# Row buffers for 32 groups, the padding written between row loads, and 79 deliveries a phase

### Which function is being tuned?

```python
x = layernorm(x + attn(x))                       # softmax(q k^T / sqrt(128)) v, then the output projection
probs = softmax(x @ Wr + br)
w, idx = top_k(probs, 2);  w = w / sum(w)
h = gelu(layernorm_e(x @ W1[e] + b1[e], g1[e], be1[e]))
y = sum over the two chosen e of w_e * (h @ W2[e] + b2[e])
out = layernorm(x + y)
```

### What does the change do?

There are 32 row buffers in place of 12. SyncE loads eight groups of phase one, then the other twelve, with a quarter of the phase-two padding (four experts) after each of groups 8, 9, 10 and 11; before, all four quarters followed group 11. Phase two's 20 groups of rows are loaded right behind, without regard to a lead over the partial rows, and in phase two SyncE loads partial rows alone. The last tile of each phase, the 80th, is no longer delivered: 16 experts' counts that sum to 8192 fill at most 79 tiles.

```diff
-    ROW_BUFFERS, OUT_BUFFERS, PARTIAL_BUFFERS = 12, 3, 4
+    ROW_BUFFERS, OUT_BUFFERS, PARTIAL_BUFFERS = 32, 3, 4
...
+        def delivered_tiles(g):
+
+            return CHUNK - 1 if g % PHASE == PHASE - 1 else CHUNK
+
...
         def await_delivery(engine, g):
-            engine.wait_ge(delivered[g % OUT_BUFFERS], 16 * CHUNK * (g // OUT_BUFFERS + 1))
+            engine.wait_ge(delivered[g % OUT_BUFFERS],
+                           16 * sum(delivered_tiles(i) for i in range(g % OUT_BUFFERS, g + 1, OUT_BUFFERS)))
...
-            LEAD = 7
+
+            FIRST = 8
             await_scattered(0)
-            for g in range(ROW_BUFFERS):
+            for g in range(FIRST):
                 rows(g)
-            pads(1, range(0, E, 4))
-            for g in range(ROW_BUFFERS, PHASE):
+            for g in range(FIRST, PHASE):
                 rows(g)
+                if 4 * (g - FIRST) < E:
+                    pads(1, [4 * (g - FIRST)])
             await_scattered(1)
-            for g in range(PHASE, PHASE + LEAD):
+            for g in range(PHASE, GROUPS):
                 rows(g)
             sp.wait_ge(part_pad_in, 16 * E)
             for g in range(PHASE - OUT_BUFFERS, PHASE):
                 await_delivery(sp, g)
             for g in range(PHASE, GROUPS):
                 partial_rows(g)
-                if within(g + LEAD):
-                    rows(g + LEAD)
             for g in range(GROUPS - OUT_BUFFERS, GROUPS):
                 await_delivery(sp, g)
...
-                for t in range(CHUNK):
+                for t in range(delivered_tiles(g)):
                     index = rows[:, t, column:column + 1].bitcast(U32)
```

More of the change, by code:

```diff
@@ L64, in post_ln_moe_layer @@
     GROUPS = 2 * PHASE
-    ROW_BUFFERS, OUT_BUFFERS, PARTIAL_BUFFERS = 12, 3, 4
+    ROW_BUFFERS, OUT_BUFFERS, PARTIAL_BUFFERS = 32, 3, 4
     PLACE, TOKEN, GATE = D, D + 1, D + 2
-    assert CHUNK * PHASE <= P and 2 * E <= P and PHASE > ROW_BUFFERS
+    assert CHUNK * PHASE <= P and 2 * E <= P and GROUPS > ROW_BUFFERS > PHASE
     with ExitStack() as ctx, ExitStack() as late:
```

### Where does the old version spend its time?

One profiled execution on the slowest core, in us unless ns is written; L12 is line 12 of the kernel. 1 busy time (PEld: TensorE's weight loads), 2 busy tenths in 40 slices (PEclk: granted clock), 3 DMA queues, 4 the chain that ended last, 5 costly groups with the idle time before them and its releaser, 6 DMA issues.

```text
span 587.0 us, 12439 instructions
## 1 busy us (share of the span) xinstructions
PE 499.6 (85%) x3019; PEld 388.7 (66%) x3019; DVE 432.7 (74%) x2069; ACT 357.8 (61%) x868; POOL 354.9 (60%) x450
## 2 busy tenths in 40 slices
PE   8999999999999999999984579959998368888740
PEld 5877777777777778777763257747876256666530
DVE  5879788778887788888876357747877188888970
ACT  3757987567665766657652046646776257877740
POOL 1011157576566665766777776775777347767775
PEclk9999999999999999999997699989999769898855
DMA  5900000011001100010000565555431145555310
GB/s 171 276 12 1 1 18 30 29 37 33 20 24 39 38 25 23 29 39 32 29 29 29 138 150 141 152 149 139 110 95 52 41 127 148 139 147 144 107 45 0
DMA packets 54677, 43.85 MB, mean 75 GB/s; under 512 B 10825, under 2 KB 48409, under 8 KB 54608
## 3 DMA queue, kind: packets, MB, share of 16 engines
q1 hardware_dynamic: 44240, 25.44, 16.8%
q0 software_dynamic: 9216, 17.07, 8.9%
q10 hardware_dynamic: 1152, 0.54, 0.4%
HBM read 22.73 MB, written 22.35 MB: 77 GB/s over the span
## 4 chain that ended last, share of the span: by engine, by line
PE 52%; DVE 12%; SPq 11%; issue 10%; POOL 8%; DMA 3%; ACT 3%; POOLq 0%; ACTq 0%; DVEq 0%
PE value_sum L599 9%; PE turned L579 9%; POOL partial_rows L486 5%; SPq L346 5%; PE scores L499 5%; PE scores L501 4%; PE scores L500 4%; SPq L353 4%; PE work L608 2%; PE value_sum L501 2%; PE value_sum L499 2%; PE value_sum L500 2%; SPq L338 2%; DVE raw_max L1053 2%; DVE row_out L1339 2%
## 5 line engine op out<-in xcount | busy, mean ns | idle before, releaser
L446 POOL DMA_INDIRECT routed_rows<-x,place x128 | 125.7, 982 | 46.8 <-issue 33.7
L486 POOL DMA_INDIRECT out_dram<-row_out,row_in x80 | 78.7, 984 | 42.2 <-issue 25.1
L486 POOL DMA_INDIRECT partial_rows<-row_out,row_in x80 | 78.8, 984 | 31.0 <-issue 22.5
L1053 DVE TENSOR_REDUCE raw_max<-scores 128x1 f32<-128x1024 f32 x64 | 78.2, 1221 | 15.5 <-PE scores L501 14.9
L943 ACT ACTIVATE actT<-turned,g_cols 128x128 f32<-128x128 f32 x160 | 60.4, 457 | 41.6 <-PE turned L755 41.6
L825 ACT ACTIVATE probs<-scores,minus_max 128x1024 f32<-128x1024 f32 x64 | 72.1, 1127 | 9.6 <-DVE minus_max L1055 9.6
L579 PE MATMUL turned<-ident,probs 128*128 128x128 f32 x512 | 67.1, 274 | 2.7 <-ACT probs L825 2.5
L836 ACT COPY pT<-turned 128x512 f32<-128x512 f32 x64 | 37.4, 585 | 45.0 <-PE turned L579 45.0
L579 PEld LDWEIGHTS turned<-ident,probs 128*128 128x128 f32 x512 | 58.2, 141 | 10.0 <-ACT probs L825 5.1
L599 PE MATMUL value_sum<-pT,x_tok 128*128 128x512 f32 x128 | 60.2, 594 | 0.0
L499 PE MATMUL scores<-xT_hi,qT_hi 128*128 128x512 f32 x128 | 55.3, 432 | 0.2 <-DVE xT_lo L1005 0.2
(11 more groups left out here) (225 smaller groups left out, 1145.1 us busy)
## 6 DMA issues: line engine op xcount, KB each, us to landing
row_in<-routed_rows SPq DMA_DIRECT2D x160, 66.0 KB
partial_in<-partial_rows SPq DMA_DIRECT2D x80, 64.0 KB
x_tok<-in_L_attn_x_dram SPq DMA_DIRECT2D x8, 512.0 KB, 4.6
routed_rows<-x,place POOLq DMA_INDIRECT x128, 2.4
routed_rows<-pad_row SPq DMA_DIRECT2D x24, 66.0 KB
partial_rows<-row_out,row_in POOLq DMA_INDIRECT x80
out_dram<-row_out,row_in POOLq DMA_INDIRECT x80
partial_rows<-pad_row SPq DMA_DIRECT2D x16, 64.0 KB
```

Of the source, the lines that this page charges most:

```text
L446: pool.indirect_dma_start(routed[s], bass.IndirectOffsetOnAxis(ap=place[rows_buffer(C)][:, t, s:s + 1], axis=0), x1[rows_buffer(C)][:, t, ...
L486: pool.indirect_dma_start(target, bass.IndirectOffsetOnAxis(ap=index, axis=0), row_out[g % OUT_BUFFERS][:, t, :], None, bounds_check=size ...
L1053: then(dve.tensor_reduce(raw_max[:, b:b + 1], scores[b][:], AX.XY, ALU.max, negate=True))
```

### How long did it take before?

| | |
|---|---|
| median time | 589.81 us (589.0 to 590.73) |
| profiled execution | 588.84 us, span 587.0 us |
| busy: TensorE, VectorE, ScalarE, GpSimd | 499.6, 432.7, 357.8, 354.9 us |
| L486, deliveries to partial rows (x80) | 78.8 us, 984 ns each, 31.0 us idle before them |
| L486, deliveries to the output (x80) | 78.7 us, 984 ns each, 42.2 us idle before them |
| DMA engines' busy share at 400 to 420, 440 to 460, 480 to 500 us | 0.53, 0.14, 0.54 |

### Did it help?

Faster: a run takes 0.69% less time than it did.

The changed kernel takes 585.68 us (median of 4 runs, 585.59 to 586.48) against 589.96 us before (4 runs): 4.3 us less, ratio 0.9931, 95% interval 0.9914 to 0.9948. The profiled execution took 585.74 us with a span of 583.9 us. That of before was 588.84 us, 1.1 us under its own median, so the two traces show 3.1 us of the 4.3.

What follows compares the result with a forecast made beforehand. GpSimd, at one delivery every 1.29 us, was taken to bound both phases. Terms 1.3 + 3.5 + 0.6 + 1.3 (last delivery saved) - 0.5 = 6.2 us, from 589.8 to 583.5 us, range 580.5 to 587.0.

Steps and rivals of the forecast that it cites:

- Phase one saves one delivery, 1.3 us.: End of phase one: the idle time before 400.03 us stays, so only one left-out GpSimd delivery is gained, 1.3 us.
- I charge 0.5 us: Phase boundary: 27 row groups after group 12 keep SyncE until 458 to 464 us before partial rows, a 0.5 us loss.
- Some 3.5 of the 3.9 us back: Phase two: surplus from partial rows sharing SyncE's queue with row loads; moving those loads away returns some 3.5 us.
- The first delivery comes perhaps 0.6 us earlier: Start of phase two: group 21's partial rows follow directly on group 20's, bringing the first delivery perhaps 0.6 us earlier.
- This stall stays: Phase one: TensorE's 5.8 us wait for row group 12, behind GpSimd's idle 4.55 us, stays; group 12 lands about as before.
- The rival: SyncE before phase two: 27 groups issue at 3.48 us, partial rows start some 22 us late, about 605 us; slower: 0.05.

### Why was the prediction right or wrong?

The forecast was 583.5 us, faster; measured were 585.68 us, 4.3 us less than 589.96 and not 6.2. The direction and the bound (GpSimd, one delivery every 1.29 us in both phases) were right; two gains were put too large and one loss too small, and the cause given for phase two's idle time is not borne out.

**The main cause.** GpSimd's stream of deliveries got shorter, and SyncE's loads took part of that back where the phases meet. In the traces before and after, phase one's last delivery ends 0.55 us earlier, partial rows start 1.33 us later after it, the first output delivery follows them 0.65 us sooner, and phase two's deliveries take 3.15 us less, 1.29 us of it the delivery left out. By the medians, 79 deliveries a phase put alone into the old kernel gave 585.87 us (3.8 us less), the changed kernel with all 80 gave 585.98 us (3.3 us less), and both together gave 4.3 us less, each with an interval of 1.0 to 1.4 us either way. They do not add. One reason is read from the traces: in the changed kernel SyncE issues 28 row groups in 74.06 us without a pause and is through at 463.41 us, so phase two's partial rows start 3.11 us after GpSimd's last delivery instruction of phase one, in place of 1.78 us, and a delivery saved in phase one ends in part in that wait. With the last three row groups loaded later, SyncE was free and the distance was 1.78 us again. That can hide one delivery at most, some 1.3 us; the parts overlap by 2.8 us, and where the rest goes is not shown.

**"Phase one saves one delivery, 1.3 us."** 0.55 us came. From the 33rd delivery on phase one ran 1.17 us shorter, about the delivery left out, but the 33rd itself came 0.62 us later (400.65 against 400.03 us). In the old kernel with 79 deliveries phase one's last delivery ended 1.22 us earlier.

**"I charge 0.5 us" for SyncE's late loads.** The estimate of 458 to 464 us for their end held, at its late end: 2.65 us a group, 463.41 us. The cost was 1.33 us (3.11 less 1.78), so that with the 0.55 us above partial rows started 0.78 us later than before (464.16 against 463.38). DMA engines were busy 0.55 to 0.59 of the time there (400 to 460 us), so it was the issuing, not the moving, that ran out. The Trainium skill, "DMA: Bandwidth & Descriptors", section "Rules for kernel authors", says that spreading DMAs over issuing engines brings no bandwidth and only saves sequencer issue time; that is what was short here, but no run here moved loads to another engine.

**"Some 3.5 of the 3.9 us back" in phase two.** This is the step that failed most: the forecast put all of phase two's idle time beyond 1.29 us a delivery down to partial rows that share SyncE's queue with row loads. 1.9 us came back (3.9 to 2.0 us), and the runs do not bear that reason out: with the row loads put back between the partial rows, but 32 buffers kept, VectorE waited for partial rows again (5.7 us after the first wait), and the idle time stayed at 2.1 us. Half of the 3.9 us was never such a wait: the pause before the 114th delivery, inside a group, was 2.18 us against the usual 0.30 us. It went to 0.81 us after the change, which is 1.4 of the 1.9 us and, for the forecast, luck; pauses before four groups from 502 to 519 us (1.5 us beyond the usual) went too; and the pause before the third group of phase two grew from 0.92 to 1.94 us, which took 1.0 us back. The same 1.94 or 1.95 us stands in all six further kernels, in the old one with the deliveries alone and in the changed one with all 80, so no one part of the change can be its cause in all of them. It lies where TensorE's granted clock is low after its 9.3 us wait for phase two's first sums: 0.59 at 460 to 480 us (0.57 before) and 0.90 at 480 to 500 us (1.00 before), with eight products at 2.08 us in place of 1.16 us. That the clock causes the pause was not tried.

**"The first delivery comes perhaps 0.6 us earlier"** once partial rows start: right, 11.37 us in place of 12.02 us (475.53 less 464.16; 475.40 less 463.38). It is 11.35 to 11.48 us in all five kernels whose first partial rows follow each other, and 12.02 to 12.13 us in the three that load rows between them.

**"This stall stays", since the same loads and writes stand ahead of group 12.** The premise held (group 12 issued at 389.35 us, 388.24 before). GpSimd's idle 4.55 us in phase one did not show, since the first delivery came 3.43 us later, so the deliveries were no longer ahead of the rows; but the end of phase one gained nothing by that, as the 33rd delivery shows. The late start was not the doing of the changed loads: in the old kernel with 79 deliveries, whose loads are the old ones, the first delivery was at 357.34 us and the stall was missing too. The 33rd delivery starts at 399.49 to 400.65 us in seven of the eight profiles, whether the first was at 354.30 or at 357.96 us, and at 398.02 us in the eighth. With the padding in one block again the time was the same, 585.79 us.

**The rival** that was named, 3.48 us a row group and 605 us, did not happen: a group took 2.65 us, and phase one's deliveries kept their 1.29 us. The 3.48 us had been waits for buffers: with the rows interleaved as before but 32 buffers, the same 60 loads took 40.37 us in place of 52.18 us.

Open: where the 2.8 us of overlap between the two halves of the change go beyond the 1.3 us at the boundary; what makes the pause before the 114th delivery; and what freeing SyncE is worth by the clock. Three kernels free it: against its own partner the one with rows interleaved is 0.6 us faster, the one with three groups held back 2.8 us, and the same with 80 deliveries 0.2 us. In the second the traces put 2.82 us into phase one, ahead of any difference between the programs, so its 2.8 us are probably in part luck.

### What carries over to other kernels?

When work is moved ahead of a boundary to free a queue behind it, add up that queue's whole issue time up to the boundary: 28 groups at 2.65 us ended 1.3 us too late, and with three groups held back that 1.3 us was gone. Two savings ahead of the same wait need not add (3.8 and 3.3 us alone, 4.3 us together): find which engine ends that wait after the change, not before. Before a pause is put down to a wait, look whether the program waits there at all: the longest one in phase two's deliveries, 2.18 us, lay where it does not. Leave out work that is known to do nothing on the engine that sets the end: the 80th delivery of a phase, which places no token, took GpSimd 1.29 us like any other. And where executions of one kernel differ by more than the effect looked for, check that two traces agree up to the place where their programs part: here they differed by 2.82 us ahead of it.

### What did the runs show of the hardware that was not expected?

The start of phase one varies from execution to execution by more than most of the effects looked for: its first delivery was at 354.30 to 357.96 us in the eight profiles, whose kernels all load the first eight row groups alike. TensorE's granted clock goes with it, though not in strict order (1.00 at 354.30 us, 0.89 at 355.65, 0.77 at 356.46, 0.66 at 356.50, 0.68 to 0.71 in the four from 357.34 us on). From 335 to 350 us, before and after (busy us of each engine, granted clock, DMA share, GB/s):

```profile
335.00:350.00 15.00, 11.05 (x72) 7.24 (x70) 6.53 (x41) 4.73 (x12) 11.34 (x13) 1.00 0.59 142
```

```profile
335.00:350.00 15.00, 12.40 (x54) 7.92 (x52) 4.69 (x29) 1.83 (x4) 11.34 (x13) 0.69 0.62 142
```

and TensorE's first row transposes and products of phase one, after:

```profile
340.06 0.63 PE L736 MATMUL scores<-ident,row_in 128*128 128x128 f32 x4 [2.59 <-DMA row_in<-routed_rows]
...
342.09 2.08 PE L745 MATMUL scores<-weights,inT 128*128 x8
```

Before, TensorE had waited 1.76 us for the first rows and eight products took 1.16 us, at the 2.4 GHz level; after, it waited 2.59 us, the clock fell to the 1.2 GHz level behind the first transposes, and eight products took 2.08 us. Less than 1 us more of waiting became 3.4 us at the first delivery, together with rows that were issued 1.5 us later; by the 33rd delivery 0.62 us of it was left (400.03 and 400.65 us). The old kernel with 79 deliveries had a clock of 0.68 in this stretch, where the kernel before, with the same program up to there, had 1.00. The Trainium skill, "TensorE: Matmul & The Clock Gate", section "What's actually happening", says of the start of a kernel that the number of slow matmuls differs between runs of the same kernel; this pair agrees, in the middle of a kernel.
